# A two-layer decoder kernel: first loads, weight centring and expert weight pieces are moved to other places

**Profiler page.** One profiled execution on the slowest core, in us unless ns is written; L12 is line 12 of the kernel. 1 busy time (PEld: TensorE's weight loads), 2 busy tenths in 40 slices (PEclk: granted clock), 3 DMA queues, 4 the chain that ended last, 5 costly groups with the idle time before them and its releaser, 6 DMA issues. The chain is left out here.

```text
span 2794.4 us, 49866 instructions
## 1 busy us (share of the span) xinstructions
PE 2401.1 (86%) x16388; PEld 1884.8 (67%) x16388; DVE 1893.6 (68%) x4393; ACT 1515.3 (54%) x3016; POOL 1359.5 (49%) x1313
## 2 busy tenths in 40 slices
PE   5999999479999668999999999887998987799991
PEld 3666666369999645656656566555887776799981
DVE  3888888456565347777777777754777775567773
ACT  3777777345555336776767676662433432223443
POOL 4677777444443254554545545402665555002556
PEclk9999999789999878999999999997999998899996
DMA  2222221252121001111111111114332433445885
GB/s 66 66 77 61 76 76 50 60 146 96 66 74 52 25 18 37 37 42 41 41 41 38 43 43 37 33 35 137 102 121 99 155 111 108 156 139 186 256 249 179
DMA packets 234395, 242.72 MB, mean 87 GB/s; under 512 B 34670, under 2 KB 220272, under 8 KB 233888
## 3 DMA queue, kind: packets, MB, share of 16 engines
q1 hardware_dynamic: 212576, 193.14, 22.6%
q0 software_dynamic: 20480, 46.39, 5.5%
q10 hardware_dynamic: 1088, 0.00, 0.0%
HBM read 133.82 MB, written 101.25 MB: 84 GB/s over the span
## 5 line engine op out<-in xcount | busy, mean ns | idle before, releaser
L1527 DVE TENSOR_REDUCE f_nm<-f_raw 128x4 f32<-128x1024 f32 x256 | 312.8, 1222 | 108.5 <-PE f_raw L1641 105.7
L1353 POOL TENSOR_TENSOR f_hm<-f_hm,f_mhalf 128x64 f32<-128x64 f32 x32 | 366.4, 11449 | 2.7
L1420 ACT ACTIVATE f_PT<-f_sco 128x1024 f32<-128x1024 f32 x256 | 262.2, 1024 | 97.3 <-PE f_sco L1658 97.2
L2368 POOL DMA_INDIRECT d_pick<-expert_out,e_out_slots x128 | 141.0, 1102 | 255.4 <-DMA expert_out<-d_eo 154.4
L910 ACT ACTIVATE b_hT<-b_H,b_b1r 128x512 f32<-128x512 f32 x128 | 88.2, 689 | 163.5 <-PE b_H L1039 148.1
L1658 PE MATMUL f_sco<-f_q4T,f_k4T 64*128 64x256 f32 x1024 | 130.6, 335 | 50.1 <-DMA f_q4T<-f_nmT 35.6
L2387 ACT ACTIVATE d_hh<-d_H 128x512 fp32r<-128x512 f32 x85 | 50.8, 598 | 205.2 <-PE d_H L2473 205.2
L1895 POOL DMA_INDIRECT expert_in<-g_xm,e_slots x128 | 131.0, 1024 | 40.2 <-issue 37.0
L677 PE MATMUL a_bank<-a_w,a_xnT 128*128 128x512 f32 x256 | 127.0, 620 | 21.9 <-ACT a_xnT L394 21.9
L1054 PE MATMUL b_O<-b_w2l,b_hTh 128*128 128x256 f32 x512 | 144.9, 283 | 0.0
L1054 PE MATMUL b_O<-b_w2h,b_hTl 128*128 128x256 f32 x512 | 144.7, 283 | 0.0
(11 more groups left out here) (367 smaller groups left out, 7758.8 us busy)
## 6 DMA issues: line engine op xcount, KB each, us to landing
d_xs<-expert_in SPq DMA_DIRECT2D x85, 256.0 KB
expert_out<-d_eo SPq DMA_DIRECT2D x85, 256.0 KB
x_scratch<-a_x SPq DMA_DIRECT2D x64, 256.0 KB, 2.2
b_w<-in_L_ffn_W_dram SPq DMA_DIRECT2D x16, 1024.0 KB
a_x<-in_x_dram SPq DMA_DIRECT2D x32, 256.0 KB
a_cx<-in_ctx_dram SPq DMA_DIRECT2D x32, 256.0 KB
f_x<-x_scratch SPq DMA_DIRECT2D x32, 256.0 KB
f_q4T<-f_nmT SPq DMA_DIRECT2D x128, 64.0 KB, 2.3
```

Of the source, the lines that this page charges most:

```text
L1353: g.tensor_tensor(hm[b % 2][:, :], hm[b % 2][:, :], mhalf[:, :], ALU.pow).then_inc(hroot, 1)
L1420: s.activation(PT[n % 3][:, t, :, :], heads(SCO), ACT.Exp, scale=float(DH) ** -0.5).then_inc(probs_ready, 1)
L1527: v.tensor_reduce(nm[:, t, g * HG:(g + 1) * HG], heads(RAW), AX.X, ALU.max, negate=True)\
L2368: g.indirect_dma_start(pick[b % GR][:, t, c, :], None, ex.eo_d[k], bass.IndirectOffsetOnAxis(ap=ex.out_slots[:, b, t, c:c + 1], axis=0), b ...
```

**Starting point.**

| what | us |
|---|---|
| time, median of three | 2791.55 |
| profiled execution | 2796.21 |
| its span in the trace | 2794.4 |
| TensorE (PE) matmuls busy | 2401.1 (86%) |
| VectorE (DVE) busy | 1893.6 (68%) |
| ScalarE (ACT) busy | 1515.3 (54%) |
| GpSimd (POOL) busy | 1359.5 (49%) |

**Task.**

```python
x = x + L0_attn(layernorm(x))                 # single-head attention
x = x + L0_xattn(layernorm(x), ctx, ctx)      # decayed running sum over the sequences
x = x + L0_ffn(layernorm(x))                  # one of 8 experts per token, 256 -> 1024 -> 256, GELU
x = x + L1_attn(layernorm(x))                 # 16 heads of 16 channels, q and k layer-normalised per head
x = x + L1_xattn(layernorm(x), ctx)           # each token attends to itself and its 256 context rows
x = x + L1_ffn(layernorm(x))                  # the best 2 of 8 experts per token, 256 -> 256 -> 256, ReLU
```

**Modification.**

- Phase B: the table of tile 0 is loaded alone; the rest of the table and the bias b1 are issued after the first tile's gather has landed, and the first w2 behind them. The gather of tile 1 waits for the rest of the table.
- The copies of gamma and beta and the centring of the q and k weights go from the start of the attention pass to the end of phase B, on DVE after its last residual. In the attention pass the remaining constants are made after the first tile's square root (GpSimd) and normalisation (DVE).
- Cross pass: the expert weights are loaded and split in sixteen pieces (one expert of one weight each, 128x512 elements) into six buffers, one per round, from round 8 on, instead of four quarters; the last split is in round 27 instead of 33.
- The first five tiles of the experts phase are loaded at the end of the cross pass, into buffers that now live there.

```diff
@@ phase B, sync queue
-            sync.dma_start(idx[:, :, :], table_d.rearrange("(k p t) o -> p k (t o)", p=P, t=NT)).then_inc(table_in, 16)
+            table = table_d.rearrange("(k p t) o -> p k (t o)", p=P, t=NT)
+            sync.dma_start(idx[:, 0:1, :], table[:, 0:1, :]).then_inc(tile0_in, 16)
             for e in range(NE):
...
                 if e:
                     sync.wait_ge(w2_split, e)
-                sync.dma_start(w2[:, :, :], w2_v[e]).then_inc(w2_loaded, 16)
-                if e == 0:
+                else:
+                    sync.wait_ge(gathered[0], 16 * NT)
+                    sync.dma_start(idx[:, 1:TILES, :], table[:, 1:TILES, :]).then_inc(table_in, 16)
                     sync.dma_start(b1[:, :, :], a["L0_ffn_b1"].rearrange("e (c p) -> p e c", p=P),
                                    allow_slow_non_contiguous=True).then_inc(b1_loaded, 16)
+                sync.dma_start(w2[:, :, :], w2_v[e]).then_inc(w2_loaded, 16)
@@ phase B, DVE
             residual(TILES - 1)
+            next_weights.prepare(dve, v)
@@ Layer1Weights
+    def prepare(self, dve, v):
+        D, H, C = self.D, self.H, self.D // P
+        dve.wait_ge(self.loaded, 16 * self.count)
+        for n in range(2):
+            for tile in (self.gam, self.bet):
+                v.tensor_copy(tile[:, n * H + 1:(n + 1) * H, :],
+                              tile[:, n * H:n * H + 1, :].broadcast_to([P, H - 1, D // H])).then_inc(self.prepared, 1)
+        heads = self.wqkv[:, :, 0:2 * D].rearrange("p c (h d) -> p c h d", d=D // H)
+        v.tensor_reduce(self.mean[:, :, :], heads, AX.X, ALU.add).then_inc(self.prepared, 1)
...
+        v.tensor_tensor(heads, heads, self.mean[:, :, :].unsqueeze(3).broadcast_to([P, C, 2 * H, D // H]), ALU.subtract)\
+            .then_inc(self.prepared, 1)
@@ attention pass, GpSimd (DVE likewise)
             def row_rstd(b):
...
                 g.tensor_tensor(rs[:, :], rs[:, :], mhalf[:, 0:T], ALU.pow).then_inc(rstd, 1)
+                if b == 0:
+                    initial_values()
@@ cross pass
-        LOAD_AT, HIGH_AT, LOW_AT = [[B - lead - 5 * (3 - q) for q in range(4)] for lead in (4, 0, -1)]
+        STAGE = {"pre": 0, "sco": 1, "mix": 2, "gate": 3, "file": 4, "part0": B // 4 + 3, "part1": B // 4 + 4}
+            "sco gx", "pre stats", "pre cxT", "gate norm", "part0 high", "sco scores", "gate T", "file rows", "pre norm",
...
+            "mix mix", "sco exp", "pre T", "sco expT", "mix T", "gate logits", "mix cross", "pre g", "part1 low", "gate ranks")
...
             def load_expert_weights(q):
-                k, at = ex.quarter(q)
-                if q >= 2:
-                    sync.wait_ge(expert_w_split, q - 1)
-                sync.dma_start(ex.raw[q % 2][:, :, :, :], ex.w_d[k][:, at, :, :]).then_inc(expert_w_in[q % 2], 16)
+                k, e = ex.piece(q)
+                if q >= ex.RAW:
+                    sync.wait_ge(expert_w_split, q - ex.RAW + 1)
+                sync.dma_start(ex.raw[q % ex.RAW][:, :, :], ex.w_d[k][:, e, :, :]).then_inc(expert_w_in[q % ex.RAW], 16)
...
+            sync.wait_ge(table_step, 20)
+            sync.wait_ge(pads_filed, 16 * NE)
+            for r in range(3):
+                sync.wait_ge(filed[r], 64 * len(range(r, ex.BLOCKS[0], 3)))
+            for m in range(ex.XR - 1):
+                ex.load_tile(sync, m, 0, m)
             pad(NB_ - 1)
@@ experts phase, sync queue
-            for m in range(XR - 1):
-                load(m)
             for b in range(GR):
                 load_x5(b)
```

More of the change, by code:

```diff
@@ L791, in phase_b @@
         y = sb2("y", [P, NT, D])
-        consts, table_in = sem("consts"), sem("table_in")
+        consts, table_in, tile0_in = sem("consts"), sem("table_in"), sem("tile0_in")
         b1_loaded, b1_scaled = sem("b1_loaded"), sem("b1_scaled")
@@ L840, in _ @@
             pool.wait_ge(consts, 3 + XG)
-            pool.wait_ge(table_in, 16)
+            pool.wait_ge(tile0_in, 16)
             stand_alone(pool, pool_passed)
             def gather(k):
+                if k == 1:
+                    pool.wait_ge(table_in, 16)
+                    stand_alone(pool, pool_passed)
                 if k >= XG:
@@ L1085, in __init__ @@
         self.count = 14
+        self.prepared = nc.alloc_semaphore("c_prepared")
+        self.mean = sb("mean", [P, C, 2 * H])
+    def prepare(self, dve, v):
[7 more added lines that the diff above has]
+        v.tensor_reduce(self.mean[:, :, :], heads, AX.X, ALU.add).then_inc(self.prepared, 1)
+        dve.wait_ge(self.prepared, 5)
+        v.tensor_scalar(self.mean[:, :, :], self.mean[:, :, :], float(H) / D, None, ALU.mult).then_inc(self.prepared, 1)
+        dve.wait_ge(self.prepared, 6)
+        v.tensor_tensor(heads, heads, self.mean[:, :, :].unsqueeze(3).broadcast_to([P, C, 2 * H, D // H]), ALU.subtract)\
+            .then_inc(self.prepared, 1)
     def load(self, sync):
@@ L1116, in __init__ @@
         self.BLOCKS = (B // 2 - 1, B // 4 + 2, B // 4 - 1)
-        self.NE, self.TILE = NE, 2 * P
+        self.NE, self.TILE, self.RAW = NE, 2 * P, 6
         most = max(self.BLOCKS) * S
@@ L1137, in weights @@
         sb = lambda name, shape, dt=F32: ctx.enter_context(nc.sbuf_tensor("e_" + name, shape, dt))
-        self.raw = [sb(f"raw{n}", [P, NE // 2, C, D]) for n in range(2)]
+        self.raw = [sb(f"raw{n}", [P, C, D]) for n in range(self.RAW)]
         self.wh = [sb(f"w{n}h", [P, NE, C, D], F32R) for n in (1, 2)]
@@ L1141, in weights, with piece, load_tile @@
         self.b = [sb(f"b{n}", [P, NE, D]) for n in (1, 2)]
+        self.XR = 6
+        self.xs = [sb(f"xs{n}", [P, self.TILE // P, D]) for n in range(self.XR)]
+        self.xs_loaded = [nc.alloc_semaphore(f"e_xs_loaded{n}") for n in range(self.XR)]
         self.w_d = [a[f"L1_ffn_w{n}"].rearrange("e (c p) n -> p e c n", p=P) for n in (1, 2)]
         self.b_d = [a[f"L1_ffn_b{n}"] for n in (1, 2)]
[L1145 to L1148, removed]
+    def piece(self, q):
+        return q // self.NE, q % self.NE
+    def load_tile(self, sync, m, k, j):
+        row = sync.value_load(self.row[k][0:1, j:j + 1], min_val=0, max_val=self.xs_d.shape[0] - self.TILE)
+        sync.dma_start(self.xs[m % self.XR][:, :, :], self.xs_d[bass.ds(row, self.TILE), :]
+                       .rearrange("(t p) d -> p t d", p=P)).then_inc(self.xs_loaded[m % self.XR], 16)
     def block_of(self, b):
@@ L1216, in attention_pass @@
         on, onT = sb("on", [P, T, D]), sb("onT", [P, C, S])
-        consts, dve_consts, w_centred = sem("consts"), sem("dve_consts"), sem("w_centred")
+        consts, dve_consts = sem("consts"), sem("dve_consts")
         dve_step, dve_passed, pool_step, pool_passed = sem("dve_step"), sem("dve_passed"), sem("pool_step"), sem("pool_passed")
@@ L1230, in attention_pass @@
         pro_psum, pro_sb = sem("pro_psum"), sem("pro_sb")
+        ALL_CONSTS = 17
         rows = lambda t: t.rearrange("(b t p) d -> b p t d", t=T, p=P)
@@ L1325, in _, with initial_values @@
             g.memset(mhalf[:, :], -0.5).then_inc(consts, 1)
[L1326 to L1339, removed]
+            pool.wait_ge(consts, 3)
+            def initial_values():
+                g.memset(selh[:, :, :], 0.0).then_inc(consts, 1)
+                pool.wait_ge(consts, 4)
+                by_place = selh[:, :, :].rearrange("p (g a b) d -> p g a b d", a=2, b=2).rearrange("p g a b d -> p g a (b d)")
+                for b in range(2):
+                    part = by_place[:, :, :, b * DH:(b + 1) * DH]
+                    g.affine_select(out=part, in_=part, compare_op=ALU.not_equal, fill=1.0, base=2 * b,
+                                    pattern=[[HG, NG], [1, 2], [-1, DH]], channel_multiplier=0).then_inc(consts, 1)
+                g.memset(nm[:, :, :], 0.0).then_inc(consts, 1)
+                for tile in v32:
+                    g.memset(tile[:, :, :, :], 0.0).then_inc(consts, 1)
+                pool.wait_ge(consts, 12)
+                for tile in v32:
+                    g.memset(tile[:, :, :, DH:DH + 1], 1.0).then_inc(consts, 1)
+                pool.wait_ge(consts, 17)
             def row_rstd(b):
@@ L1359, in _ @@
             s = nc.scalar
-            act.wait_ge(consts, 17)
-            act.wait_ge(dve_consts, 6)
             def take_xnT(b):
@@ L1377, in take_v @@
             def take_v(b):
+                if b == 0:
+                    act.wait_ge(consts, ALL_CONSTS)
                 wait_full(act, "in v", b)
@@ L1395, in high @@
                 act.wait_ge(qk_ready, b + 1)
+                if b == 0:
+                    act.wait_ge(dve_consts, 2)
                 if b:
@@ L1445, in _, with initial_values @@
             v = nc.vector
[L1446 to L1466, removed]
+            def initial_values():
+                dve.wait_ge(consts, ALL_CONSTS)
+                v.tensor_copy(identr[:, :], ident[:, :]).then_inc(dve_consts, 1)
+                for t in range(T):
+                    v.tensor_copy(k4[:, t, :, 0:DH], selh[:, :, :])
```

(60 more changed lines are left out.)

**Predicted.** It took the kernel as a chain of stages with barriers, TensorE busy 86%, gains only at fill and drain. Terms 6.5 + 2.5 + 3.5 + 2 = 14.5 us, 13.5 trusted: 2778 us, range 2766 to 2787.

**After the run.** The edit hardly moved the run time (-0.48%).

The changed kernel takes 0.9952 of the time before, 95% interval 0.9941 to 0.9963 (medians 2783.81 and 2797.66 us, sixteen runs each). That is 13.4 us less, 10.4 to 16.5 (the median before times one minus the ratio). On the 2791.55 us of the kernel before, a median of only three runs, it would be 2778.2 us. The profiled execution took 2782.32 us, its span is 2780.6 us.

A forecast was written before the change was run, and what follows sets the result against it.

The forecast's parts named there:

- the change acts where stages fill and drain, not inside them: Whole kernel: TensorE busy 86% of the span, so little to gain inside stages; gains come where everything waits for one first tile.
- The attention pass, forecast at 6.5 us: Attention pass start: constants and centring moved off DVE's first tile; of 9.4 us about 8 kept, less 1.5 for scatter.
- 1.5 us for DVE disturbing the last scatter: End of the stage before the attention pass: centring under its last scatter costs about 1.5 us.
- The first mixture stage, forecast at 2.5 us: Phase B start: tile 0's gathered data about 4 us sooner with bias packets later; 2.5 kept because w2 lands later.
- w2 behind the bias held ScalarE: First mixture stage: w2 lands behind the bias and ScalarE takes it before the first GELU, cutting 4 us to 2.5.
- The cross pass, forecast at 3.5 us: Cross pass: 2 us from sixteen pieces (low part about 0.57) instead of four (2.29), plus 1.5 in the drain.
- the prediction's strongest rival: Each of sixteen pieces delays its round 1.05 us (16.8), w2 stalls GELU some 4: about 2800 us; slower given 0.05.
- The other step: Cross pass drain: 1.5 us because no part is left there, where TensorE waited 5.35 us for DVE.
- The experts phase, forecast at 2 us: Expert phase start: tiles loaded ahead remove the first load behind the barrier; barrier and padding remain; about 2 us.

**Why the prediction was right in the total and not in all of its terms.**

**The main cause.** The time fell by 13.4 us (10.4 to 16.5), and with the attention pass's change alone the kernel already took 12.0 us less (8.4 to 15.7, ratio 0.9957). Before, DVE read its first tile 11.92 us after the tile's load was issued, because it waited for GpSimd's last constant and then spread gamma and beta and centred the weights; now it reads it 2.78 us after the issue, as soon as the data are there. The first head variance (DVE's sum of the squares of each head) comes 8.0 us sooner (23.28 to 15.32 us after the load).

**That the change acts where stages fill and drain, not inside them.** The traces bear it out: TensorE's busy time is the same (2401.1 and 2399.8 us), and what they show of the gain lies at the start of stages.

**The attention pass, forecast at 6.5 us.** The step was that DVE no longer waits for constants and centring before its first tile. That was right, the size too small. The term kept 8 us at the head variance, and both traces with the whole move show 8.0 and 8.1; as forecast, GpSimd's fill still held DVE before the second tile (5.39 us of idle time). It then took off 1.5 us for DVE disturbing the last scatter (GpSimd's indirect stores) of the stage before, and that cost was 0.3 us: the last residual to the next load took 13.40 us instead of 13.07, and one scatter issue, during the centring's subtraction, took 1.29 us instead of 0.97. The Trainium skill (GPSIMD Engine Reference, Key points) says that GpSimd shares its SBUF interfaces with VectorE and contends with DVE instructions that have two SBUF inputs; the row agrees, at 0.3 us. Between the traces' 8 us and the timed 12.0 some 4 us stay unexplained, with 8 just below the interval's lower end of 8.4. The granted clock goes with part of it: it was 0.9398 in the mean over the five runs with this part alone and 0.9377 over the 29 runs of the kernel before, and among those 29 runs 0.001 more clock goes with 1.4 us less, so some 3 us go with the clock (estimate). Part of that is only that time at a low clock is gone (0.55 from the first x load to the head variance in the kernel before); whether the earlier start raised the rest or chance did is not shown. The rest of the pass, which no part of the change touches, varied from 896.8 to 909.1 us over eight traces with the same matmuls, and no effect of the move on it could be told from that.

**Which half of it.** With the copies and the centring moved alone the kernel took 2.8 us less (6.2 less to 0.8 more), with the constants deferred alone 7.3 us less (4.2 to 10.4). In the traces the first brings the head variance 3.9 us forward, the second 6.9. So the larger wait was GpSimd's fill of constants and not the centring, though the two intervals overlap. With the constants deferred, the centring fits mostly into the time in which x is on its way: statistics 3.91 us after the load, against 2.78 with both.

**The first mixture stage, forecast at 2.5 us.** The step was that the first gathered tile lands sooner when the bias is loaded behind it. The traces agree: the stage took 416.50 us with the whole change and 416.20 with this part alone, 418.89 before, and 418.72 to 419.31 in the five other kernels with the old order. The tile came 3.2 us sooner after the stage's first issue (forecast: 4), and w2 behind the bias held ScalarE for 4.12 us before the first GELU, as forecast, so that the GELU came only 1.4 us sooner; what brought the stage the other 1.0 us stays open. The change put w2 as well as the bias behind the tile's gather, and no run parts the two. In the trace before, 7,135 of the 7,466 DMA packets from 560 to 566 us, while the tile was on its way, were under 512 bytes, which speaks for the bias. The timing of this part alone, 0.6 us less (3.9 less to 2.8 more), neither shows nor excludes 2.5 us. The table of tile 0 alone had no share in it: the first gather waits 0.94 us behind the last memset with and without it.

**The cross pass, forecast at 3.5 us.** Wrong by the larger of its two steps, that sixteen pieces of the expert weights disturb DVE's loop 2 us less than four quarters. The low part of a piece takes 0.66 us on DVE (a quarter's takes 2.29), and a round of the loop with a piece takes 13.14 us (from 2052.56 to 2065.70) where one without takes 12.91, 0.23 us more. That is far from the 1.05 us per round of the prediction's strongest rival, but sixteen of them make 3.7 us, and the loop gained nothing: from the first round's start to the last one's it took 428.68 us before and 429.57 after. The other step, 1.5 us because no part is left in the drain, held: the last round's start to the padding took 35.42 us instead of 36.78, 1.4 less. In all the cross pass went from 477.13 to 476.56 us, and with the pieces alone the kernel took 0.6 us less (3.4 less to 2.2 more).

**The experts phase, forecast at 2 us.** The step was that tiles loaded ahead take the first load from behind the barrier. Half of it held: the first transposes came 2.7 us sooner after the last padding was issued (16.37 to 13.66 us). But it took the lead at the first tile for a gain at the end. In the trace of the changed kernel the matmuls took 0.41 us each (granted clock 0.50, which is 1.2 GHz) until 11.8 us after the first transposes, and 0.28 us (clock 1.00, 2.4 GHz) after that; in the trace before this took 4.8 us, so at the second tile nothing of the lead was left (27.04 and 26.98 us after the padding), and to the end it was 417.45 and 418.02 us. The Trainium skill (TensorE: Matmul & The Clock Gate, Part 1) says that the point at which the clock rises varies from run to run. The traces agree: the first short matmul came after 4.8, 7.5, 4.9, 10.1, 4.6 and 5.1 us in the six kernels without tiles loaded ahead and after 11.1 and 11.8 in the two with them. One of the six was nearly as late, so the late rise can be chance; that loading ahead brings it on is not excluded. With the tiles loaded ahead alone the kernel took 2.8 us less (5.3 less to none), so whether the lead is kept on average stays open.

**The sum.** 13.5 us was forecast and 13.4 measured, but from other parts: more from the attention pass, close to nothing from the cross pass. That the errors cancel is luck. The traces account for 8.0 us in the attention pass, 2.4 in the first mixture stage, 0.6 in the cross pass and -0.6 behind it, 10.4 in all, the lower end of the measured 10.4 to 16.5; where the other 3 us come from stays open. The four parts timed alone add up to 16.0 us, which their intervals allow.

**What to carry to other kernels.**

Ask of the first tile of each stage what its first instruction waits for, and put behind that tile every constant that it does not need; that was worth more here (7.3 us) than moving arithmetic to the stage before (2.8 us). Cutting a hidden piece of work smaller gained nothing here, as each small piece landed in the loop that sets the round: price it as extra per round times rounds, 0.23 us times sixteen in this case. And when a stage behind a barrier starts sooner, look at the second and third tile before the lead is counted.

**What the runs showed of the hardware that was not expected.**

The clock of TensorE moves a long stage by more than the parts that were changed: over eight traces the same 6,488 matmuls of the attention pass took between 803.47 and 817.93 us at a mean granted clock of 0.95 and 0.93 (1.0 is 2.4 GHz, 0.5 is 1.2 GHz), and the stretch took 896.81 and 909.05 us. The span of a single trace could not have sized any of the four parts; the stretches at the start of a stage could.

The bias load by itself shows what its small packets cost. The view by stretches of the changed kernel (start:end, length, busy us of PE, PEld, DVE, ACT and POOL, granted clock, DMA share, GB/s), with the first w1 and then with the bias on the queues:

```profile
556.00:558.00 2.00, 0.00 (x0) 0.00 (x0) 0.00 (x0) 0.00 (x0) 1.60 (x2) 0.50 1.00 412
...
568.00:570.00 2.00, 0.00 (x0) 0.00 (x0) 1.35 (x5) 0.00 (x0) 1.17 (x2) 0.50 0.96 7
570.00:572.00 2.00, 1.82 (x8) 1.57 (x8) 2.00 (x2) 0.00 (x0) 1.70 (x2) 0.50 0.94 7
```

The DMA engines are as busy (0.96 and 0.94 against 1.00) and move 7 GB/s instead of 412; the bias goes in runs of one float, 6,851 packets for 0.03 MB from 568 to 572 us. The Trainium skill (DMA: Bandwidth & Descriptors, Specifications) puts the least transfer for line rate at 512 B; the trace agrees, with 7 GB/s for four-byte runs.
